# Where VectorE's side work stands in the attention step of a fused transformer block

## The chip, the cores and the metric

The kernel runs on one core of a Trainium2 chip. The metric is the device time of one execution in microseconds (us), as a median of several runs. The profile is of one execution; its times are in us from the span's start unless marked ns. The engines are TensorE (PE in the rows, PEld for its weight loads), VectorE (DVE), ScalarE (ACT), GpSimd (POOL) and SyncE (SP).

## The reference, cut to what matters

The input is 4 x 1024 tokens of 128 features. Three stages follow each other:

```python
x = x + 0.5 * _L0_ffn_ref(_layernorm(x), gate_w, expert_bias, w_up, w_down)
x = x + _L0_attn_ref(_layernorm(x), Wq, bq, Wk, bk, Wv, bv, Wo, bo)
x = x + 0.5 * _L0_ffn_ref(_layernorm(x), gate_w, expert_bias, w_up, w_down)
```

The feed-forward stage is a mixture of 8 experts, of which every token takes two: softmax of the gate logits, the two largest weights, `gelu(x w_up) w_down` of the two experts, their weighted sum, a layer norm over the 128 features, and the addition. The attention is causal and linear, with 16 heads of 64: `relu(q)` and `relu(k)` are each multiplied by a cosine and a sine of the token's place, and the running sums over earlier tokens of `k v` and of `k` give numerator and denominator:

```python
num = jnp.einsum('bhi,bhij->bhj', qc, S_cos) + jnp.einsum('bhi,bhij->bhj', qs, S_sin)
den = jnp.sum(qc * z_cos + qs * z_sin, axis=-1)
out = num / jnp.maximum(den, 1e-06)[..., None]
```

## The kernel before, in words

All 4096 tokens stay in SBUF (`x_tok`). Products are made from fp16 pairs, a high part and the rest (the low part), in three matmuls (`three`, L967 to L969). The program of each engine is written out by hand, in order; semaphores alone tie the engines together, and nothing reorders work.

The attention stage takes the tokens in 8 blocks of 512 (n = 0 to 7, two to a batch) and in each block the heads in 8 pairs (hp = 0 to 7), which makes 64 steps; below a step is named by block and pair, as step 2.0. A step of VectorE is `step_body` in `attention_dve`:

- the scores times the decay table from PSUM (L1257, two halves), for which TensorE's score product (L1043) must be done;
- four links of the running state (L1270);
- the low part of the probabilities (L1274), behind ScalarE's high parts;
- then `beside`, the side work, if this step has any;
- the next step's key features from PSUM (L1232, two halves; waits for TensorE's key projection, L969), the low part of the previous step's output (L1241), denominator, reciprocal and division (L1285, L1288, L1290), for which TensorE's output product must be done;
- the low part of the next step's keys (L1237).

Behind the step of pair 0 stands `add_attention` (L1350), which adds the finished attention of the block before to `x_tok`.

The side work belongs to the neighbouring feed-forward stages. In blocks 1 to 4 pair 0 has `combine` (the weighted sum of the experts' rows and its statistics, L681 to L698) and, from block 2, `ln_low` (L457); pair 3 has `finish_apply` (L705, L710), pair 4 `ln_stats` (L407 to L414), pair 6 `ln_apply` (L426). In blocks 1 to 7 pair 1 has `ln_stats` and pair 2 `ln_apply` for the last stage. In block 5 each pair has up to two pieces of `gating` (L512 to L546), and step 6.0 has `route`.

GpSimd's step (`attention_pool`) is, in order: the low part of the queries (L1376, behind ScalarE's `q_hi`), the low parts of the state (L1379, L1380, behind ScalarE's `s_hi`), and the next step's queries times the trigonometric table (L1358, twice). Behind these stand, by pair: in pair 0 the output bias (L1364, waits for `add_attention`), in pair 1 the power of the layer norm (L419, waits for `ln_stats`), one gather of an expert row block in each step of blocks 0 to 3 (L665, an indirect DMA), the power for `finish_apply` in pair 1 of blocks 1 to 4 (L672), L419 again in pair 4 of blocks 1 to 4, and from step 6.1 two scatters in each step (L636, indirect DMAs).

TensorE's step is: scores, state products, the query projection, the transposed output, the key projections, then (behind the low probabilities) the output product inside the block, then (behind GpSimd's low parts) the product with the state, the value projection, the output projection. In step 5.7 `route_product` follows, which waits for the last piece of gating, and the next step's scores stand behind it.

Of the kernel before, what the change touches and what calls it, by code (L numbers as in the profile page):

```python
# [99 lines left out]
def build(nc, d):  # L100

    with ExitStack() as ctx:
# [318 lines left out]
        def ln_apply(v, r, n):  # L421

            v.wait_ge(ln_rstd, turn(r, n) + 1)
            v.wait_ge(ln_hi, turn(r, n) + 1)
            for t in range(TPB):
                i = nc.vector.tensor_scalar(xn_new[:, t, :], tile_of(x_tok, n, t), mv[:, t, 0:1], rstdh[:, t:t + 1],  # L426
                                            ALU.subtract, ALU.mult)
            i.then_inc(ln_norm, 1)
# [795 lines left out]
        def attention_dve(v):  # L1224
            def k_features(u, hp, s):

                keys = ps_pj[(5 * hp + 3) % 2].rearrange("p (c f) -> p c f", f=DH)
                to = k_trig.rearrange("p (c g f) -> p c g f", g=2, f=DH)
                wait_apart(v, a["pk_done"], s + 1)
                for g in range(2):  # L1230
                    trig = trig_cols[:, g, bass.ds(u * TPB * 2, TPB * 2)].unsqueeze(2).to_broadcast([P, TPB * 2, DH])
                    i = nc.vector.scalar_tensor_tensor(to[:, :, g, :], keys, 0.0, trig, ALU.max, ALU.mult)  # L1232
                i.then_inc(a["k_trig_done"], 1)

            def k_low(s):
                v.wait_ge(a["k_hi_done"], s + 1)
                nc.vector.tensor_tensor(k_lo, k_trig, k_hi, ALU.subtract).then_inc(a["k_lo_done"], 1)  # L1237
# [6 lines left out]
            def ahead(n, u, hp, do):  # L1244

                if hp < NHP - 1:
                    do(u, hp + 1)
                else:
                    if n < NBLK - 1:
                        do(1 - u, 0)  # L1250

            def step_body(n, u, hp):
# [19 lines left out]
                                                                (a["s_ready"], 1))[c])  # L1272
                v.wait_ge(a["probs_hi_done"], 2 * s + 2)
                nc.vector.tensor_tensor(probs_lo, probs, probs_hi, ALU.subtract).then_inc(a["probs_lo_done"], 1)  # L1274
                beside(n, hp)
                ahead(n, u, hp, lambda u_, to: k_features(u_, to, s + 1))
                if hp:
                    out_low(s - 1)
                else:
                    if n > 0:  # L1280
# [10 lines left out]
                                        rden.rearrange("p h c -> p c h").unsqueeze(3).to_broadcast([P, TPB, 2, DH]),  # L1291
                                        ALU.mult).then_inc(a["o32_done"], 1)
                ahead(n, u, hp, lambda u_, to: k_low(s + 1))

            def beside(n, hp):


                if hp == 1:
                    if n > 0:
                        v.wait_ge(a["att_x"], n)  # L1300
                        ln_stats(v, 1, n - 1)
                if hp == 2:
                    if n > 0:
                        ln_apply(v, 1, n - 1)
                if 0 < n <= EARLY:
                    late = EARLY + n - 1
                    if hp == 0:
                        combine(v, late)
                    if hp == 3:
                        finish_apply(v, late)  # L1310
                    if hp == 4:
                        v.wait_ge(f["fin_x"], late + 1)
                        ln_stats(v, 0, late)
                    if hp == 6:
                        ln_apply(v, 0, late)
                if 1 < n <= EARLY + 1 and hp == 0:
                    ln_low(v, EARLY + n - 2)
                if n == 5:
                    for j in ((0,), (), (1, 2), (3, 4), (5, 6), (7,), (8,), (9,))[hp]:
                        gating(v, 2, j)  # L1320
                if n == 6 and hp == 0:
                    route(v, 2)

            nc.vector.memset(v_hi[:, :, DH:VZ], ONE)
            nc.vector.memset(v_lo[:, :, DH:VZ], 0.0).then_inc(a["s_zero"], 1)
# [2 lines left out]
            for b in range(B):  # L1328
# [3 lines left out]
                for u in range(UPB):  # L1332
                    n = b * UPB + u
# [344 lines left out]
```

## Time and profile before

| | |
|---|---|
| time, median of 3 runs | 1274.93 us (1271.83 to 1276.02) |
| the profiled execution's own time, and its span | 1273.48 us, 1271.7 us |
| mean granted TensorE clock | 0.932 |
| busy: PE, DVE, ACT, POOL | 927.5, 1012.0, 708.9, 766.1 us |
| attention stage in the span | about 292 to 1018 us |

The page of the profile gives each engine's busy time, the span in 40 slices, and the groups that cost most. The timeline view lists one engine's instructions in order of time, equal neighbours merged into one row ("x4"): start, duration, engine, line and operation, output<-input, count, and in brackets how long the engine stood idle before the row and what released it. A merged row's duration runs from its first start to its last end.

### The profile page before, as it was taken

To read this page: it belongs to the slowest core of one execution; us is meant where nothing else is said; L and a number is where in the kernel's file an instruction comes from. 1 tells how busy PE (TensorE), PEld (TensorE's weight loads), DVE (VectorE), ACT (ScalarE), POOL (GpSimd) and SP (SyncE) were. 2 spreads that over 40 slices of the span, in tenths; PEclk is the share of its full clock that TensorE was granted. 3 is DMA by queue.
4 is the path that set the end of the run, shared out by engine and by line. 5 is a ranking of instruction groups with operands and counts; after the bars stand their busy time and mean duration, and the time that the engine had idled before them with its cause. 6 is when DMAs were issued, how large, how long until landed. Compare 5 with 4: busy or idle time off the path is not lost.

```text
span 1271.7 us, 32918 instructions
## 1 busy us (share of the span) xinstructions
PE 927.5 (73%) x12872; PEld 749.5 (59%) x12872; DVE 1012.0 (80%) x2109; ACT 708.9 (56%) x1014; POOL 766.1 (60%) x635
## 2 busy tenths in 40 slices
PE   3303988878988878878878887877988878849800
PEld 3303977766766656656656665655766657838700
DVE  7887776987888898888899888899888858628933
ACT  2112756657766666666656675755767646727600
POOL 2178736707867657657655555547887820767264
PEclk9999999989999899999999999999999979969965
DMA  9322424410000000000000000000000012334231
GB/s 338 120 110 79 141 68 110 105 43 6 8 9 8 8 6 8 8 6 8 8 6 2 2 2 2 3 1 14 14 14 14 16 49 68 101 94 123 77 94 52
DMA packets 69508, 61.77 MB, mean 49 GB/s; under 512 B 8304, under 2 KB 60016, under 8 KB 69104
## 3 DMA queue, kind: packets, MB, share of 16 engines
q1 hardware_dynamic: 60448, 42.64, 10.9%
q0 software_dynamic: 8192, 16.79, 4.2%
q8 instruction: 109, 1.79, 0.6%
q10 hardware_dynamic: 720, 0.23, 0.1%
q14 instruction: 39, 0.32, 0.1%
HBM read 30.80 MB, written 28.84 MB: 47 GB/s over the span
## 4 chain that ended last, share of the span: by engine, by line
DVE 25%; PE 25%; POOL 22%; issue 16%; ACT 10%; DMA 1%; DVEq 0%; POOLq 0%; ACTq 0%; SPq 0%
POOL xs L636 8%; POOL arena_a L1376 5%; DVE arena_a L1232 4%; ACT arena_c L1153 3%; PE bank L1043 3%; PE bank L967 3%; POOL arena_a L1358 3%; DVE arena_c L828 3%; DVE arena_b L1274 3%; POOL arena_b L665 2%; DVE xn_new L426 2%; PE bank L968 2%; PE bank L969 2%; POOL arena_c L1380 2%; PE bank L742 2%
## 5 line engine op out<-in xcount | busy, mean ns | idle before, releaser
L636 POOL DMA_INDIRECT xs<-xhl,slot_idx x128 | 155.2, 1213 | 97.5 <-issue 57.0
L803 ACT ACTIVATE arena_c<-bank,s_pre 128x1024 f32<-128x1024 f32 x92 | 102.3, 1112 | 165.1 <-PE bank L744 159.8
L1376 POOL TENSOR_TENSOR arena_a<-arena_a 128x1024 f16<-128x1024 f32 x64 | 139.7, 2184 | 54.9 <-ACT arena_a L1153 54.3
L1358 POOL TENSOR_TENSOR arena_a<-arena_b,trig_rows 128x512 f32<-128x512 f32 x128 | 160.0, 1270 | 8.6 <-issue 8.6
L1153 ACT ACTIVATE arena_c<-arena_a 128x1024 f16<-128x1024 f32 x64 | 67.6, 1057 | 162.4 <-DVE arena_a L1232 162.4
L757 PE MATMUL bank<-wdn_hi,arena_c 128*128 x736 | 130.4, 221 | 32.4 <-DVE arena_c L828 32.4
L665 POOL DMA_INDIRECT arena_b<-ys,slot_idx x96 | 108.7, 1132 | 68.0 <-DMA ys<-arena_b 40.3
L828 DVE SCALAR_TENSOR_TENSOR arena_c<-arena_c,s_h 128x1024 f16<-128x1024 f32 x92 | 125.1, 1359 | 22.2 <-ACT arena_c L808 20.2
L758 PE MATMUL bank<-wdn_hi,arena_c 128*128 x736 | 130.4, 221 | 0.0
L759 PE MATMUL bank<-wdn_lo,arena_c 128*128 x736 | 130.4, 221 | 0.0
L1153 ACT ACTIVATE arena_b<-arena_b 128x512 f16<-128x512 f32 x128 | 80.0, 625 | 62.5 <-DVE arena_b L1257 62.5
L1257 DVE TENSOR_TENSOR arena_b<-bank,decay 128x512 f32<-128x512 f32 x128 | 82.5, 686 | 38.5 <-PE bank L1043 37.9
L1379 POOL TENSOR_TENSOR arena_c<-arena_c 128x130 f16<-128x130 f32 x64 | 33.9, 530 | 123.2 <-ACT arena_c L1202 123.2
L1274 DVE TENSOR_TENSOR arena_b<-arena_b 128x1024 f16<-128x1024 f32 x64 | 93.1, 1454 | 18.7 <-ACT arena_b L1153 18.6
L808 ACT ACTIVATE arena_c<-arena_c,s_h 128x1024 f16<-128x1024 f32 x92 | 105.7, 1149 | 3.0
L742 PE MATMUL bank<-arena_b,wup_hi 128*128 128x256 f16 x368 | 104.2, 283 | 0.8
L743 PE MATMUL bank<-arena_b,wup_hi 128*128 128x256 f16 x368 | 104.1, 283 | 0.0
L744 PE MATMUL bank<-arena_b,wup_lo 128*128 128x256 f16 x368 | 104.1, 283 | 0.0
L967 PE MATMUL bank<-wo_hi,arena_c 128*128 128x128 f16 x256 | 49.5, 228 | 66.7 <-DVE arena_c L1241 66.7
L1147 ACT ACTIVATE arena_b<-bank,bq_kept 128x512 f32<-128x512 f32 x128 | 87.3, 682 | 16.4 <-PE bank L969 15.9
L1232 DVE SCALAR_TENSOR_TENSOR arena_a<-bank,trig_cols 128x512 f32<-128x512 f32 x128 | 82.3, 683 | 16.0 <-PE bank L969 15.2
L757 PEld LDWEIGHTS bank<-wdn_hi,arena_c 128*128 128x128 f16 x736 | 72.9, 99 | 35.6 <-issue 34.5
(227 smaller groups left out, 3717.6 us busy)
## 6 DMA issues: line engine op xcount, KB each, us to landing
arena_b<-xs SPq DMA_DIRECT2D x92, 128.0 KB
ys<-arena_b SPq DMA_DIRECT2D x92, 128.0 KB
xs<-arena_c SPq DMA_DIRECT2D x2, 3072.0 KB, 18.0
arena_a<-in_w_up SPq DMA_DIRECT2D x1, 2048.0 KB, 14.0
arena_b<-in_w_down SPq DMA_DIRECT2D x1, 2048.0 KB, 14.1
xs<-xhl,slot_idx POOLq DMA_INDIRECT x128, 2.3
out_x<-x_tok SPq DMA_DIRECT2D x8, 256.0 KB, 2.7
arena_b<-ys,slot_idx POOLq DMA_INDIRECT x96
```

The source lines that it names most:

```text
L636: nc.gpsimd.indirect_dma_start(d["xs"][half], bass.IndirectOffsetOnAxis(slot_idx[:, half, choice, t:t + 1], axis=0), xhl[:, half, t, :], N ...
L665: nc.gpsimd.indirect_dma_start(rows_of(q)[:, t, choice, :], None, d["ys"][half], bass.IndirectOffsetOnAxis(slot_idx[:, half, choice, at:at ...
L742: nc.tensor.matmul(dst, w_hi, x_hi, start=True, stop=False)
L757: nc.tensor.matmul(dst, hi, w_hi, start=(c + s == 0), stop=False, skip_group_check=True)
L758: nc.tensor.matmul(dst, lo, w_hi, start=False, stop=False, skip_group_check=True)
L759: i = nc.tensor.matmul(dst, hi, w_lo, start=False, stop=(c + s == CH), skip_group_check=True)
L828: nc.vector.scalar_tensor_tensor(h_lo[G % 4], h32[G % 2], s_h[:, 0:1], h_hi[G % 4], ALU.mult, ALU.subtract).then_inc(f["lo_done"], 1)
L1153: nc.scalar.activation(dst, src, ACT.Copy, scale=scale).then_inc(done, 1)
L1232: i = nc.vector.scalar_tensor_tensor(to[:, :, g, :], keys, 0.0, trig, ALU.max, ALU.mult)
L1274: nc.vector.tensor_tensor(probs_lo, probs, probs_hi, ALU.subtract).then_inc(a["probs_lo_done"], 1)
L1358: i = nc.gpsimd.tensor_tensor(q_trig[h], q_relu[h], trig_rows[:, bass.ds(u * BLK, BLK)], ALU.mult)
L1376: nc.gpsimd.tensor_tensor(q_lo, arena_a[:, 0:2 * BLK], q_hi, ALU.subtract).then_inc(a["q_lo_done"], 1)
```

## The change

`beside` is called at the end of `step_body`, behind the low part of the next step's keys (L1237), and no longer behind the low part of the probabilities (L1274). `route` of step 6.0 alone stays at the old place. `add_attention` still follows the whole step. No instruction is added or taken away, and the programs of TensorE, ScalarE, GpSimd and SyncE are word for word the same.

```diff
                 nc.vector.tensor_tensor(probs_lo, probs, probs_hi, ALU.subtract).then_inc(a["probs_lo_done"], 1)
-                beside(n, hp)
+                if n == 6 and hp == 0:
+                    route(v, 2)
                 ahead(n, u, hp, lambda u_, to: k_features(u_, to, s + 1))
...
                 ahead(n, u, hp, lambda u_, to: k_low(s + 1))
+                beside(n, hp)
...
                     for j in ((0,), (), (1, 2), (3, 4), (5, 6), (7,), (8,), (9,))[hp]:
                         gating(v, 2, j)
-                if n == 6 and hp == 0:
-                    route(v, 2)
```

VectorE's program around step 2.0, before: from the low probabilities (L1274) over `combine` and `ln_low` to the key features.

```order
L1274 TENSOR_TENSOR arena_b<-arena_b 128x1024
L681 TENSOR_SCALAR zt<-xhl,w 128x128 x4
L686 SCALAR_TENSOR_TENSOR zt<-xhl,w,zt 128x128 x4
L691 BN_STATS fst<-zt 128x6 x4
L695 BN_AGGR fmv<-fst 128x2 x4
L698 TENSOR_SCALAR fvar<-fmv 128x4
L457 SCALAR_TENSOR_TENSOR xT_lo<-xT,xT_hi 128x512
L1232 SCALAR_TENSOR_TENSOR arena_a<-bank,trig_cols 128x8x64 x2
L1241 TENSOR_TENSOR arena_c<-bank,arena_c 128x512
```

The same work of VectorE now, from the low part of the keys (L1237) over the end of step 2.0 into step 2.1.

```order
L1237 TENSOR_TENSOR arena_c<-arena_a,arena_c 128x1024
L681 TENSOR_SCALAR zt<-xhl,w 128x128 x4
L686 SCALAR_TENSOR_TENSOR zt<-xhl,w,zt 128x128 x4
L691 BN_STATS fst<-zt 128x6 x4
L695 BN_AGGR fmv<-fst 128x2 x4
L698 TENSOR_SCALAR fvar<-fmv 128x4
L457 SCALAR_TENSOR_TENSOR xT_lo<-xT,xT_hi 128x512
L1350 SCALAR_TENSOR_TENSOR x_tok<-bank,s_att,x_tok 128x512
L1257 TENSOR_TENSOR arena_b<-bank,decay 128x512 x2
L1270 SCALAR_TENSOR_TENSOR arena_c<-bank,arena_c 128x130 x4
L1274 TENSOR_TENSOR arena_b<-arena_b 128x1024
```

`combine` and `ln_low` have moved from behind L1274 to behind L1237, and now stand ahead of `add_attention` (L1350), for which GpSimd's L1364 waits.

VectorE's program in step 2.1, before: `ln_stats` between the low probabilities and the key features.

```order
L1270 SCALAR_TENSOR_TENSOR arena_c<-bank,arena_c 128x130 x4
L1274 TENSOR_TENSOR arena_b<-arena_b 128x1024
L407 BN_STATS st<-x_tok 128x6 x4
L411 BN_AGGR mv<-st 128x2 x4
L414 TENSOR_SCALAR var<-mv 128x4
L1232 SCALAR_TENSOR_TENSOR arena_a<-bank,trig_cols 128x8x64 x2
```

The end of step 2.1 on VectorE now, and the start of step 2.2.

```order
L1237 TENSOR_TENSOR arena_c<-arena_a,arena_c 128x1024
L407 BN_STATS st<-x_tok 128x6 x4
L411 BN_AGGR mv<-st 128x2 x4
L414 TENSOR_SCALAR var<-mv 128x4
L1257 TENSOR_TENSOR arena_b<-bank,decay 128x512 x2
L1270 SCALAR_TENSOR_TENSOR arena_c<-bank,arena_c 128x130 x4
L1274 TENSOR_TENSOR arena_b<-arena_b 128x1024
```

L414, for which GpSimd's L419 waits, is now the last instruction of step 2.1 and no longer stands in its middle.

## Rows read from the trace of the kernel before

**Rows 1.** Timeline of VectorE, step 0.7 without side work and step 1.0's start.

```profile
358.28 1.29 DVE L1257 TENSOR_TENSOR arena_b<-bank,decay 128x512 f32<-128x512 f32 x2 [0.60 <-PE bank L1043]
...
362.93 1.29 DVE L1232 SCALAR_TENSOR_TENSOR arena_a<-bank,trig_cols 128x512 f32<-128x512 f32 x2 [0.58 <-PE bank L969]
...
365.83 1.34 DVE L1237 TENSOR_TENSOR arena_c<-arena_a,arena_c 128x1024 f16<-128x1024 f32 x1
367.76 1.29 DVE L1257 TENSOR_TENSOR arena_b<-bank,decay 128x512 f32<-128x512 f32 x2 [0.60 <-PE bank L1043]
```

**Rows 2.** Timeline of VectorE, first instruction of steps 2.0 to 2.7.

```profile
464.17 1.29 DVE L1257 TENSOR_TENSOR arena_b<-bank,decay 128x512 f32<-128x512 f32 x2
...
480.58 1.29 DVE L1257 TENSOR_TENSOR arena_b<-bank,decay 128x512 f32<-128x512 f32 x2 [1.11 <-PE bank L1043]
...
492.04 1.29 DVE L1257 TENSOR_TENSOR arena_b<-bank,decay 128x512 f32<-128x512 f32 x2 [0.32 <-PE bank L1043]
...
503.09 1.29 DVE L1257 TENSOR_TENSOR arena_b<-bank,decay 128x512 f32<-128x512 f32 x2 [0.34 <-PE bank L1043]
...
516.70 1.29 DVE L1257 TENSOR_TENSOR arena_b<-bank,decay 128x512 f32<-128x512 f32 x2 [1.20 <-PE bank L1043]
...
528.69 1.29 DVE L1257 TENSOR_TENSOR arena_b<-bank,decay 128x512 f32<-128x512 f32 x2 [0.77 <-PE bank L1043]
...
538.91 1.29 DVE L1257 TENSOR_TENSOR arena_b<-bank,decay 128x512 f32<-128x512 f32 x2 [0.69 <-PE bank L1043]
...
549.94 1.29 DVE L1257 TENSOR_TENSOR arena_b<-bank,decay 128x512 f32<-128x512 f32 x2 [0.34 <-PE bank L1043]
```

**Rows 3.** Timeline of VectorE, inside steps 2.0 and 2.1.

```profile
466.75 1.23 DVE L1274 TENSOR_TENSOR arena_b<-arena_b 128x1024 f16<-128x1024 f32 x1
467.89 2.70 DVE L681 TENSOR_SCALAR zt<-xhl,w 128x128 f32<-128x128 f32 x4
...
478.72 0.75 DVE L1350 SCALAR_TENSOR_TENSOR x_tok<-bank,s_att,x_tok 128x512 f32<-128x512 f32 x1
...
486.54 1.15 DVE L414 TENSOR_SCALAR var<-mv 128x4 f32<-128x4 f32 x1
```

**Rows 4.** Timeline of GpSimd, steps 2.0 and 2.1.

```profile
469.24 2.48 POOL L1358 TENSOR_TENSOR arena_a<-arena_b,trig_rows 128x512 f32<-128x512 f32 x2
479.64 1.27 POOL L1364 TENSOR_TENSOR x_tok<-x_tok,bo_row 128x512 f32<-128x512 f32 x1 [7.92 <-DVE x_tok L1350]
481.06 0.99 POOL L665 DMA_INDIRECT xhl<-ys,slot_idx  x1
482.06 2.15 POOL L1376 TENSOR_TENSOR arena_a<-arena_a 128x1024 f16<-128x1024 f32 x1
```

**Rows 5.** Timeline of VectorE, the last two blocks of the program.

```profile
1256.90 1.11 DVE L705 TENSOR_SCALAR zt<-zt,fmv,frstdh 128x128 f32<-128x128 f32 x4 [5.89 <-POOL frstdh L672]
1258.05 0.69 DVE L710 TENSOR_TENSOR x_tok<-x_tok,zt 128x512 f32<-128x512 f32 x1
1258.85 0.87 DVE L681 TENSOR_SCALAR zt<-arena_b,w 128x128 f32<-128x128 f32 x4
...
1262.25 0.17 DVE L698 TENSOR_SCALAR fvar<-fmv 128x4 f32<-128x4 f32 x1
```

**Rows 6.** Timeline of GpSimd, around the end of step 0.7.

```profile
368.05 2.15 POOL L1376 TENSOR_TENSOR arena_a<-arena_a 128x1024 f16<-128x1024 f32 x1
```

**Rows 7.** Timeline of VectorE, step 6.2.

```profile
869.89 7.10 DVE L1274 TENSOR_TENSOR arena_b<-arena_b 128x1024 f16<-128x1024 f32 x1 [0.24 <-ACT arena_b L1153]
```

**Rows 8.** Timeline of GpSimd, step 6.2.

```profile
869.17 0.95 POOL L636 DMA_INDIRECT xs<-xhl,slot_idx  x1 [0.30 <-issue]
870.14 2.14 POOL L1376 TENSOR_TENSOR arena_a<-arena_a 128x1024 f16<-128x1024 f32 x1
...
876.06 1.82 POOL L636 DMA_INDIRECT xs<-xhl,slot_idx  x1 [0.17 <-issue]
```

**Rows 9.** Stretches, behind step 1.0's `combine`: us; busy (instructions) PE, PEld, DVE, ACT, POOL; PEclk.

```profile
378.50:385.00 6.50, 5.05 (x52) 4.32 (x53) 5.32 (x10) 3.46 (x5) 1.88 (x2) 0.50 0.00 0
```

## The prediction, made before the change was run

> **What bounds the kernel now.** I read the page first, then the attention stage step by step in VectorE's timeline, then GpSimd's timeline beside it. The attention stage is a loop in which VectorE is seldom idle. A step without side work shows where it waits: 0.60 us ahead of L1257 for TensorE's scores, 0.58 ahead of L1232 for TensorE's key projection [rows 1]. From the start of L1257 to the end of L1237 such a step takes 365.83 + 1.34 - 358.28 = 8.89 us, and with the wait for the scores 9.48. Both waits have one origin: ScalarE, which turns the halves of L1257 into high parts and between them empties the banks that the projections need. So neither goes by itself.
>
> A step with side work is longer by less than the work, since the work fills the 0.58, and L1232 then never waits. The eight steps of block 2 run 16.41, 11.46, 11.05, 13.61, 11.99, 10.22, 11.03 us and on [rows 2]. The waits ahead of L1257 stay where the work stands in the middle: 0.32 to 1.20 [rows 2].
>
> The second thing to see is that the side work is dear where it stands. The four L681 of step 2.0 take 2.70 us [rows 3] beside GpSimd's L1379, L1380 and L1358, which end at 469.24 + 2.48 = 471.72 [rows 4]; with GpSimd silent the same form takes 0.87, the four L705 1.11, and a whole `combine` 1262.25 + 0.17 - 1258.85 = 3.57 [rows 5]. L414 takes 1.15 [rows 3] against 0.17 for its like, L698 [rows 5]. VectorE's instructions with two inputs in SBUF, and these scalings, wait for GpSimd's. Where the side work stands decides which GpSimd instruction it meets, and that is what the change alters most.
>
> **What the move does to one step.** Nothing is added or removed; the sum is over lengths of steps. First, every step with a piece before it loses the wait for the scores and a short one ahead of L1274, since TensorE and ScalarE run ahead during the piece. Step 2.0, whose scores stood ready, shows this state: L1274 starts 466.75 - 464.17 = 2.58 after L1257, without a wait [rows 2, 3]. It keeps the 0.58, which no work fills now. I take 8.65 to the end of L1237, a quarter less than 8.89 (an estimate, from the smaller part of the 0.60). Swapping one wait for the other is worth about nothing by itself; the gains and losses are in what GpSimd does.
>
> **Pair 0, blocks 1 to 4.** GpSimd stands still during the moved `combine`: its L1364 waits for L1350, which now follows. So the piece takes 3.57, L457 0.6 (taken as L710, 0.69 less the overlap), L1350 0.66: 8.65 + 4.83 = 13.4 against 16.41. Gain 3.0, four times: 12.0.
>
> **Pair 3.** In blocks 1 to 3 GpSimd's gather follows L1358, then L1376, which ends 368.05 + 2.15 - 367.17 = 3.03 after L1237 [rows 1, 6]. The L705 fit ahead of L1376, L710 stands behind it: 8.65 + 3.03 + 0.69 = 12.4 against 13.61. Gain 1.25, four times: 5.0.
>
> **Pair 4.** GpSimd has passed its gather and waits for L414, so L414 loses 1.15 - 0.17 = 0.98; the 0.77 ahead of step 2.5 goes, a quarter us goes ahead of L1274, 0.58 comes: 1.4. Against it stands TensorE's clock. Behind step 1.0's `combine`, after TensorE had stood still, the granted clock was 0.50, the 1.2 GHz level, for 6.5 us [rows 9]. The moved `finish_apply` leaves TensorE idle about as long as before, and the slow stretch now meets the key projection. Bounds 0 and 2; I take 0.5. Gain 0.9, four times: 3.6.
>
> **Pair 6.** `ln_apply` costs 1.11, ahead of L1376: 8.89 + 1.11 = 10.0 against 11.03, three times 1.0. Block 4 has no gathers, L1376 follows L1237 at once and holds three of the four: 1.0 lost. Together 2.0. Pairs 5 and 7 start with everything ready: 0.2 each, 1.6.
>
> **Pair 1, where the price is.** L1364 starts 0.17 after L1350's end (479.47), L1376 2.59 after it [rows 3, 4]. Before, TensorE's late scores (1.11) kept VectorE behind GpSimd. Now L1257 starts at L1350's end, L1376 comes 2.67 into the step, and L1274 arrives at 2.58, in the last tenth of the gather, with L1376, L1379, L1380 and L1358 queued behind it. From one side: L1274 waits for L1376 alone, to 4.8; the step takes 12.3 with some slow clock, 0.8 more than 11.46. From the other: step 6.2. There L1274 arrived at 869.89, 0.23 before an indirect DMA ended (869.17 + 0.95), and took 7.10 us [rows 7, 8]: it got in only when GpSimd paused, at 876.06 - 0.17 = 875.89, after a run of 5.75 [rows 8]. In pair 1 the run would end at 2.67 + 5.75 = 8.4, L1274 at 9.5, L1237 near 13.8, with a slow clock 14.6, `ln_stats` 1.4 behind: 16, or 4.5 lost. Behind L1274 are queued the key features, the division and so TensorE's scores: all is late by it. I take 4.5, since row 869.89 is the nearest; three blocks: 13.5. Block 4 has no gather: 0.3.
>
> On this the Trainium skill speaks too, on the page "SBUF — State Buffer", "Who interferes with whom": VectorE and GpSimd share one port pair, whoever starts first holds it for the whole instruction, and the other blocks until it ends. By that rule L1274 would wait for one instruction. The L681 beside GpSimd's run agree with it, the 7.10 us do not. By the rule the sum is the first rival's.
>
> **Pair 2.** GpSimd's L419 waits for L414, now the end of pair 1. So L419, gather, L672 and L1376 run from the step's start: three of about 1.0 (as the 0.99 of L665) and 2.15 [rows 4], and the state's low parts come at 6.8 or, with L1274 let in between, 8. That is 2 later than TensorE's output needs them. L1274 arrives just after L672 has started. Bounds: 0, and 4.5 as in pair 1; I take 2.0, since the L681, which also arrive at an instruction's start, got in. Three blocks: 6.0; block 4 without a gather 0.3.
>
> **Blocks 5 to 7.** The gating pieces meet L1376 (2.15) right behind L1237: nothing covers it in pairs 5 and 7, where in 5.7 TensorE's `route_product` and the scores also stand behind it: 4.3 lost, and 0.8 in pairs 2 to 4, against 2.6 gained by `ln_stats` and the swap. Net 2.5 lost, bounds 0 and 6. Blocks 6 and 7 gain 0.85 each by `ln_stats`: 1.7.
>
> **Sum.** 12.0 + 5.0 + 3.6 + 2.0 + 1.6 - 13.8 - 6.3 - 2.5 + 1.7 = 3.3 us gained. Behind the stage the last feed-forward follows in the same order, so it passes to the end whole. The profiled execution took 1273.48 (span 1271.7, 1.8 around it), so 1270.2; the median is 1.45 above it: 1271.6, forecast 1271.
>
> **The rivals.**
> *No lockout.* L1274 waits for one GpSimd instruction each time: pair 1 costs 2.4 + 0.3 in place of 13.8, gain 14.4, time 1260. For it: the L681 got in between back-to-back instructions. Against it: the 7.10 us [rows 7].
> *Lockout in pair 2 as well.* A slower outcome, by one mechanism: L414 at the end of pair 1 starts GpSimd's longest run when step 2 starts, and L1274 is shut out until L1358's end. Three blocks lose 2.5 more, block 4 3.0, so 3.3 gained becomes 7.2 lost: 1282. It decides when L1274 arrives while L665 is not yet through, a tenth of a us earlier than I reckon.
> *Nothing but a swap.* GpSimd holds the moved pieces as long at the end as in the middle, and is not late for pairs 1 and 2: 1275. For it: L1376's 2.15 stand there. Against it: L1364 and L419 wait for these very pieces.
>
> **Chances and range.** Forecast 0.50 (own range 1262 to 1279, from the bounds of the clock and block 5), no lockout 0.24, lockout in both 0.21, swap 0.05. The range of 1256 to 1283 leaves 2 in 10 out. What a measurement can tell from no change is 0.3%, 3.8 us. Faster: half of the forecast's, nearly all of the first rival's: 0.47; same: 0.15 + 0.02 + 0.07 + 0.04 = 0.28; slower: 0.25.
>
> **What would show it.** Right: pair 0 of blocks 1 to 4 near 13.4; L705 and `ln_apply` near 1.1 in blocks 1 to 3; L414 at 0.17; L1274 of steps 1.1, 2.1 and 3.1 at 6 to 7 us while L1274 of 1.2, 2.2 and 3.2 takes 1.5 to 2.5; L1232 waiting 0.58 in steps behind a piece. Wrong: no L1274 over 3 us in pair 1 (then 1260); L1274 over 5 us in pair 2 too (then slower); or `combine` still at 6 us, because GpSimd did not wait for L1350.

## The result, and the profile after

The changed kernel takes 1292.6 us (median of 10 runs, 1284.43 to 1297.44) beside 1274.25 (1269.14 to 1277.37, 10 runs) of the kernel before on the same chip: 1.0146 times as long, 95% interval 1.0119 to 1.0174. Forecast were 1271 and a range of 1256 to 1283. The prediction was wrong, and in the sign: it had 3 us gained.

Lengths of steps below run from the start of L1257 in one step to its start in the next, as in the prediction. From step 0.0 to step 7.7 the profiled executions differ by 16.0 us; what lies ahead of the stage is the same code in all kernels here, and its end alone moved by up to 3.7 us between them (first L1257 at 289.4 to 293.1 us). So causes are read from the stage, verdicts from the ratios. Steps also differ between profiles where no edit touched them: pair 4 over blocks 1 to 4 was 2.0 and 2.6 us shorter in two kernels that leave its piece in the middle, and blocks 6 and 7 together ran from 0.2 us shorter to 2.7 longer in six kernels that leave them as before. So a difference of a us or two is read as a cause only where the time of an instruction shows it.

In the page's groups (line, engine, operation, shapes and count; busy time in us and mean ns of one; idle time ahead of them and its releaser), after:

```profile
L1274 DVE TENSOR_TENSOR arena_b<-arena_b 128x1024 f16<-128x1024 f32 x64 | 111.6, 1743 | 10.2 <-ACT arena_b L1153 10.0
...
L1257 DVE TENSOR_TENSOR arena_b<-bank,decay 128x512 f32<-128x512 f32 x128 | 82.2, 684 | 20.1 <-PE bank L1043 19.5
```

and before:

```profile
L1257 DVE TENSOR_TENSOR arena_b<-bank,decay 128x512 f32<-128x512 f32 x128 | 82.5, 686 | 38.5 <-PE bank L1043 37.9
...
L1274 DVE TENSOR_TENSOR arena_b<-arena_b 128x1024 f16<-128x1024 f32 x64 | 93.1, 1454 | 18.7 <-ACT arena_b L1153 18.6
```

The wait for the scores (L1257) fell by 18.4 us, to half; the prediction had it gone behind every moved piece. L1274 took 18.5 us more in the same 64 instructions. It does no more work, so it was held: below, an instruction is called held when its row is longer than the 1.23 us (L1274) or 1.11 us (the four L426 or L705) that it takes undisturbed.

Timeline of VectorE after, the first L1257 of steps 2.0 to 2.7 and what was held in them (from L1275 on its lines stand one higher than before, L1286 for L1285). The first row is from step 1.2, the last two are from steps 3.2 and 4.2:

```profile
399.87 3.93 DVE L1274 TENSOR_TENSOR arena_b<-arena_b 128x1024 f16<-128x1024 f32 x1 [0.23 <-ACT arena_b L1153]
...
468.48 1.29 DVE L1257 TENSOR_TENSOR arena_b<-bank,decay 128x512 f32<-128x512 f32 x2
...
477.06 0.86 DVE L681 TENSOR_SCALAR zt<-xhl,w 128x128 f32<-128x128 f32 x4
...
481.80 1.28 DVE L1257 TENSOR_TENSOR arena_b<-bank,decay 128x512 f32<-128x512 f32 x2
...
484.27 7.08 DVE L1274 TENSOR_TENSOR arena_b<-arena_b 128x1024 f16<-128x1024 f32 x1
...
497.89 1.28 DVE L1257 TENSOR_TENSOR arena_b<-bank,decay 128x512 f32<-128x512 f32 x2
...
500.37 1.23 DVE L1274 TENSOR_TENSOR arena_b<-arena_b 128x1024 f16<-128x1024 f32 x1
...
506.87 0.23 DVE L1286 TENSOR_SCALAR arena_c<-bank,s_eps 128x8 f32<-128x8 f32 x1 [2.81 <-PE bank L969]
...
509.26 3.76 DVE L426 TENSOR_SCALAR xn_new<-x_tok,mv,rstdh 128x128 f32<-128x128 f32 x4
512.95 1.28 DVE L1257 TENSOR_TENSOR arena_b<-bank,decay 128x512 f32<-128x512 f32 x2
...
522.27 2.94 DVE L705 TENSOR_SCALAR zt<-zt,fmv,frstdh 128x128 f32<-128x128 f32 x4
...
525.86 1.28 DVE L1257 TENSOR_TENSOR arena_b<-bank,decay 128x512 f32<-128x512 f32 x2
...
530.97 1.29 DVE L1232 SCALAR_TENSOR_TENSOR arena_a<-bank,trig_cols 128x512 f32<-128x512 f32 x2 [1.41 <-PE bank L969]
...
536.41 0.17 DVE L414 TENSOR_SCALAR var<-mv 128x4 f32<-128x4 f32 x1
536.49 1.28 DVE L1257 TENSOR_TENSOR arena_b<-bank,decay 128x512 f32<-128x512 f32 x2
...
539.14 1.78 DVE L1274 TENSOR_TENSOR arena_b<-arena_b 128x1024 f16<-128x1024 f32 x1
...
546.98 1.29 DVE L1257 TENSOR_TENSOR arena_b<-bank,decay 128x512 f32<-128x512 f32 x2 [0.69 <-PE bank L1043]
...
555.70 3.70 DVE L426 TENSOR_SCALAR xn_new<-x_tok,mv,rstdh 128x128 f32<-128x128 f32 x4
559.32 1.27 DVE L1257 TENSOR_TENSOR arena_b<-bank,decay 128x512 f32<-128x512 f32 x2
...
610.49 1.11 DVE L426 TENSOR_SCALAR xn_new<-x_tok,mv,rstdh 128x128 f32<-128x128 f32 x4
...
695.98 2.94 DVE L1274 TENSOR_TENSOR arena_b<-arena_b 128x1024 f16<-128x1024 f32 x1
```

GpSimd beside it, steps 1.2, 2.1, 2.2, 2.6 and 4.2:

```profile
400.14 2.12 POOL L1376 TENSOR_TENSOR arena_a<-arena_a 128x1024 f16<-128x1024 f32 x1
...
482.06 1.27 POOL L1364 TENSOR_TENSOR x_tok<-x_tok,bo_row 128x512 f32<-128x512 f32 x1 [6.00 <-DVE x_tok L1350]
483.48 0.99 POOL L665 DMA_INDIRECT xhl<-ys,slot_idx  x1
484.48 2.14 POOL L1376 TENSOR_TENSOR arena_a<-arena_a 128x1024 f16<-128x1024 f32 x1
486.57 0.43 POOL L1379 TENSOR_TENSOR arena_c<-arena_c 128x130 f16<-128x130 f32 x1
486.96 0.86 POOL L1380 TENSOR_TENSOR arena_c<-arena_c 128x390 f16<-128x390 f32 x1
487.79 2.47 POOL L1358 TENSOR_TENSOR arena_a<-arena_b,trig_rows 128x512 f32<-128x512 f32 x2
498.07 1.05 POOL L419 TENSOR_TENSOR rstdh<-var,minus_half 128x4 f32<-128x4 f32 x1 [7.81 <-DVE var L414]
...
502.49 2.12 POOL L1376 TENSOR_TENSOR arena_a<-arena_a 128x1024 f16<-128x1024 f32 x1
...
504.94 0.86 POOL L1380 TENSOR_TENSOR arena_c<-arena_c 128x390 f16<-128x390 f32 x1
...
554.84 1.79 POOL L665 DMA_INDIRECT xhl<-ys,slot_idx  x1
556.65 2.14 POOL L1376 TENSOR_TENSOR arena_a<-arena_a 128x1024 f16<-128x1024 f32 x1
...
695.71 2.13 POOL L1376 TENSOR_TENSOR arena_a<-arena_a 128x1024 f16<-128x1024 f32 x1
```

Five things are to be seen. Step 2.0 fell from 16.41 [rows 2] to 481.80 - 468.48 = 13.32 us; the L681 take 0.86 in place of 2.70 [rows 3], GpSimd being silent until L1364. In step 2.1 L1274 arrives 0.21 before L1376 starts and ends at 491.35, behind the last of L1358 (490.26): the whole run of five instructions (L1358 is two) went first, and the step grew from 11.46 [rows 2] to 16.09. In step 2.2 L1274 is free (1.23), but GpSimd's run, which waits for L414, brings the state's low parts only at 504.94 + 0.86 = 505.80, so L1286 waits 2.81 for TensorE; then the four L426 take 3.76 beside L665 and L1376. In step 2.6 the L426 take 3.70 again, and the step grew from 11.03 [rows 2] to 559.32 - 546.98 = 12.34 us. And the same step can go another way in another block: in step 1.2 L1274 took 3.93 us, and in step 3.2 the four L426 took 1.11, since the gather had ended at 610.35 and L1376 started only at 611.58.

### The profile page after: what moved, and what is told of

Same layout as the page of the kernel before. It is cut to its first block, busy times and chain, and to the rows that moved or that the text cites. A ratio compares the mean times of both kernels' runs of the same rounds, so it can differ in the third digit from the quotient of the medians.

```text
span 1289.6 us, 32923 instructions
## 1 busy us (share of the span) xinstructions
PE 941.7 (73%) x12872; PEld 757.8 (59%) x12872; DVE 1009.6 (78%) x2109; ACT 710.4 (55%) x1014; POOL 768.5 (60%) x635
## 3 DMA queue, kind: packets, MB, share of 16 engines
q8 instruction: 109, 1.79, 0.6%
## 4 chain that ended last, share of the span: by engine, by line
DVE 26%; POOL 26%; PE 24%; issue 15%; ACT 6%; DMA 1%; DVEq 0%; POOLq 0%; SPq 0%; ACTq 0%
POOL xs L636 9%; POOL arena_a L1376 6%; POOL arena_a L1358 3%; PE bank L967 3%; DVE arena_c L1237 3%; PE bank L969 3%; DVE arena_c L828 3%; PE bank L968 3%; POOL arena_b L665 2%; POOL arena_c L1380 2%; DVE arena_a L1232 2%; DVE arena_b L1274 2%; ACT arena_b L1147 2%; PE bank L742 2%; PE bank L744 2%
## 5 line engine op out<-in xcount | busy, mean ns | idle before, releaser
L1358 POOL TENSOR_TENSOR arena_a<-arena_b,trig_rows 128x512 f32<-128x512 f32 x128 | 160.0, 1270 | 8.3 <-issue 8.3
L1376 POOL TENSOR_TENSOR arena_a<-arena_a 128x1024 f16<-128x1024 f32 x64 | 137.5, 2149 | 23.6 <-ACT arena_a L1153 22.8
L665 POOL DMA_INDIRECT arena_b<-ys,slot_idx x96 | 108.7, 1132 | 68.1 <-DMA ys<-arena_b 40.5
L1274 DVE TENSOR_TENSOR arena_b<-arena_b 128x1024 f16<-128x1024 f32 x64 | 111.6, 1743 | 10.2 <-ACT arena_b L1153 10.0
L1379 POOL TENSOR_TENSOR arena_c<-arena_c 128x130 f16<-128x130 f32 x64 | 34.8, 544 | 132.3 <-ACT arena_c L1202 132.1
L1232 DVE SCALAR_TENSOR_TENSOR arena_a<-bank,trig_cols 128x512 f32<-128x512 f32 x128 | 82.3, 684 | 37.1 <-PE bank L969 37.0
L1257 DVE TENSOR_TENSOR arena_b<-bank,decay 128x512 f32<-128x512 f32 x128 | 82.2, 684 | 20.1 <-PE bank L1043 19.5
L727 PE MATMUL bank<-ident_h,arena_b 128*128 128x128 f16 x368 | 37.9, 229 | 67.3 <-DMA arena_b<-xs 42.0
```

What stands on the lines that cost most here:

```text
L665: nc.gpsimd.indirect_dma_start(rows_of(q)[:, t, choice, :], None, d["ys"][half], bass.IndirectOffsetOnAxis(slot_idx[:, half, choice, at:at ...
L1358: i = nc.gpsimd.tensor_tensor(q_trig[h], q_relu[h], trig_rows[:, bass.ds(u * BLK, BLK)], ALU.mult)
L1376: nc.gpsimd.tensor_tensor(q_lo, arena_a[:, 0:2 * BLK], q_hi, ALU.subtract).then_inc(a["q_lo_done"], 1)
```

## The experiments

Main theory: the loss is VectorE held behind GpSimd (L1274 behind the run in pair 1, called the lockout below; L426 behind gather and L1376), and GpSimd late in pair 2. Rival one, the clock: TensorE stood at 0.50, its lower level, for 92.1 us of the stage in 19 stretches, before for 58.0 in 12. Rival two: GpSimd is merely late wherever it waits for a moved piece, and no instruction's arrival matters.

The runs together. Ratios are to the kernel before on the same chip, with 95% intervals; the other columns are us against the profile of before: the stage (step 0.0 to 7.7), and pairs 0 to 4 and 6 over blocks 1 to 4.

| kernel | median | ratio | stage | pair 0 | 1 | 2 | 3 | 4 | 6 |
|---|---|---|---|---|---|---|---|---|---|
| changed kernel | 1292.6 | 1.0146 (1.0119-1.0174) | +16.0 | -12.3 | +14.1 | +10.9 | -4.2 | -6.5 | +4.5 |
| pair 0 alone | 1277.0 | 1.0044 (1.0027-1.0060) | +3.6 | -12.5 | +15.1 | 0.0 | +0.4 | -2.0 | 0.0 |
| pairs 3, 4 alone | 1267.2 | 0.9965 (0.9948-0.9981) | -6.6 | +0.1 | +1.1 | 0.0 | -3.4 | -5.3 | 0.0 |
| pair 6 alone | 1275.5 | 1.0024 (1.0009-1.0039) | +6.7 | -0.5 | +0.3 | 0.0 | 0.0 | -0.2 | +4.5 |
| pair 6, no gather beside it | 1277.1 | 1.0038 (1.0020-1.0055) | +3.6 | +2.2 | +1.1 | 0.0 | +0.1 | -0.6 | +2.1 |
| gather first | 1273.1 | 1.0021 (1.0000-1.0043) | +1.3 | -11.8 | -2.1 | +11.7 | -3.0 | -6.2 | +4.5 |
| gather, power first | 1270.1 | 0.9979 (0.9961-0.9997) | -2.4 | -11.8 | -1.9 | +6.3 | -4.5 | -6.0 | +4.5 |
| gather first, pair 1 mid | 1268.7 | 0.9979 (0.9963-0.9995) | -2.3 | -11.8 | +0.4 | +4.7 | -4.3 | -6.4 | +4.5 |
| two spare L1270 | 1295.1 | 1.0173 (1.0148-1.0199) | +18.1 | -12.2 | +14.2 | +13.2 | -4.5 | -6.3 | +4.5 |
| five spare L1270 | 1276.7 | 1.0026 (1.0001-1.0050) | +0.9 | -12.5 | +1.0 | +8.6 | -3.7 | -6.5 | +4.5 |
| busy TensorE | 1288.8 | 1.0138 (1.0115-1.0161) | +11.4 | -12.2 | +10.1 | +9.0 | -3.7 | -6.3 | +4.5 |
| before, gather first | 1274.5 | 1.0020 (1.0001-1.0040) | +5.7 | 0.0 | -2.2 | +5.7 | +1.0 | -2.6 | 0.0 |
| pairs 0, 3, 4, gather first | 1254.4 | 0.9860 (0.9837-0.9884) | -17.3 | -12.2 | +0.4 | 0.0 | -3.4 | -6.3 | 0.0 |

### One piece at a time

`beside` stands in the middle as before, but at the end where a condition, `late_piece`, holds:

```diff
+                if not late_piece(n, hp):
+                    beside(n, hp)
                 ahead(n, u, hp, lambda u_, to: k_features(u_, to, s + 1))
...
                 ahead(n, u, hp, lambda u_, to: k_low(s + 1))
-                beside(n, hp)
+                if late_piece(n, hp):
+                    beside(n, hp)
```

**Pair 0 alone** (`1 <= n <= EARLY and hp == 0`; `EARLY` is 4).

> Of the change only pair 0's pieces in blocks 1 to 4 (combine, and the low part behind it) stand at the end; all others stand in the middle as before. Main theory (GpSimd's run holds VectorE's L1274): pair 0 gains 12.3 us over its four steps as in the changed kernel, and pair 1 loses as there, with L1274 of steps 1.1, 2.1 and 3.1 at about 7 us, because GpSimd's bias addition follows L1350 and so its run of four starts as pair 1 starts: some +14, less the 4 by which pair 1's own piece no longer stands at its end; pair 2 near its length before. Net 0 to 2 us lost: 1274 to 1276. Rival, the clock (TensorE's slow stretches make the loss wherever a piece stands at the end): pair 1 loses only a part, L1274 short, and the gain of pair 0 stays: 1262 to 1266. Rival, a late GpSimd without a port: L1274 short, but the state's low parts late, pair 1 loses 4 to 8: 1266 to 1270.

The price sits where the theory has it. L1274 of steps 1.1, 2.1 and 3.1 is held, though pair 1's piece is back in the middle:

```profile
478.15 7.08 DVE L1274 TENSOR_TENSOR arena_b<-arena_b 128x1024 f16<-128x1024 f32 x1
```

Pair 1 lost 15.1, not some 10: the piece's new place had not cost the 4 us in pair 1 that the expectation took off, and the time, 1277.0, lies a us above the range. Moving `combine` alone gains nothing: 1.0044.

**Pairs 3 and 4 alone** (`hp in (3, 4)`).

> Of the change only the pieces of pairs 3 and 4 in blocks 1 to 4 (finish_apply and the statistics behind it) stand at the end. Main theory: each step's gain or loss belongs to what GpSimd does beside it, so these two keep what they gained in the changed kernel, 4.2 and 6.5 us over four steps, and give 1.0 back in pair 5: about 9.7 gained, 1264 to 1266. Rival, the clock: the gains seen in pairs 3 and 4 were only work moved across step borders and come back behind them, as slow stretches of TensorE or as longer waits in pair 5: 1271 to 1275.

Pairs 3 and 4 keep 3.4 and 5.3 of their gains, with 1.03 back in pair 5; this is less than 9.7 in the sum, and the time lies between the two forecasts. Pair 5's 0.28 a step is there in every run with pair 4's piece at the end: L419, released by L414, now stands ahead of L1376, which meets L1274 (539.14, 1.78 above).

**Pair 6 alone** (`hp == 6`).

> Of the change only the piece of pair 6 in blocks 1 to 4 (ln_apply) stands at the end. The prediction had it at 2.0 us gained: 1272. Main theory: the second L426 arrives while GpSimd's indirect DMA runs and is held through it and L1376 behind it, about 2.9 us; pair 6 loses 4.4 over four steps as in the changed kernel, and pair 7 up to 2.6 more behind it: 1278 to 1281. Rival (pair 6 lost only through what pairs 1 to 4 had made late): L426 as before, 1272 to 1275.

Pair 6 lost 4.47, as in the changed kernel. Pair 7 behind it lost nothing in the sum (-0.1; three steps 0.3 shorter, one 0.8 longer), so this piece by itself doesn't bring the 2.6 of the changed kernel.

**Pair 6 without a gather beside it.** The same, and GpSimd issues pair 6's gather in pair 7:

```diff
-                        if n < EARLY:
-                            gather(g, EARLY + n, (hp,))
+                        if n < EARLY and hp != 6:
+                            gather(g, EARLY + n, (6, 7) if hp == 7 else (hp,))
```

> Only the piece of pair 6 in blocks 1 to 4 at the end, as in the run that moved this piece alone, and the gather of pair 6 issued in pair 7 together with that one's, so that in blocks 1 to 3 no gather stands beside L426. Main theory (the gather and L1376 behind it hold the second L426, 2.93 us): L426 falls to the 2.15 us of block 4, held by L1376 alone, and pair 6 loses 0.5 a step in place of 1.3: 2.3 us gained in pair 6 of blocks 1 to 3; what two gathers cost in pair 7 is open, 0 to 3: 1271 to 1276. Rival (the gather doesn't hold L426, which was the reading in the prediction; L1376 holds it whenever it comes): L426 stays at 2.9.

L426 and GpSimd in step 1.6 of this kernel (L1382 is L1376):

```profile
450.30 2.92 DVE L426 TENSOR_SCALAR xn_new<-x_tok,mv,rstdh 128x128 f32<-128x128 f32 x4
```

```profile
450.46 2.16 POOL L1382 TENSOR_TENSOR arena_a<-arena_a 128x1024 f16<-128x1024 f32 x1 [1.17 <-ACT arena_a L1153]
```

The four take 2.92 in place of 3.70 and pair 6 loses 0.5 a step, as in block 4. So the gather holds L426 too. The Trainium skill has on the page "SBUF — State Buffer", "Who interferes with whom", that VectorE's scalings can take the ports it shares with GpSimd, and that a DMA from GpSimd's queue needs them for its descriptors; the 1.79 us of L665 beside L426 in step 2.6, for 0.99 in step 2.1, agree. The time, 1277.1, lies a us above the expected range: the second gather of pair 7 makes GpSimd's L1376 later, and it holds L1274 of steps 1.0 to 4.0 (1.55 to 1.93 us), which are 0.3 to 0.8 us longer.

### The lockout of pair 1

**Gather first.** The changed kernel, but pair 0's gather stands ahead of the bias addition:

```diff
+                        if n < EARLY and hp == 0:
+                            gather(g, EARLY + n, (hp,))
                         if hp == 0:
                             if n > 0:
                                 add_bias(n - 1)
...
-                        if n < EARLY:
+                        if n < EARLY and hp > 0:
                             gather(g, EARLY + n, (hp,))
```

> The changed kernel whole, but GpSimd issues the gather of pair 0 ahead of its bias addition, so that the indirect DMA runs while VectorE is in combine and no longer ends just as L1274 of pair 1 arrives. Main theory: with the gather gone from pair 1's start L1274 meets the run at another point and is not shut out through it; L1274 of 1.1, 2.1 and 3.1 drops from 7.1 to under 4 us, pair 1 falls from +4.8 us a step to between 0 and +1, as in block 4, which has no gather: 11 to 14 us gained, 1278 to 1281. Rival, a late GpSimd without a port: the state's low parts come at the same time, since the bias addition still waits for L1350 and only about 1 us leaves the run in front of them, so 3 us gained at most: 1289 or more. Rival, the clock: nothing of this changes how long TensorE stands still at the end of pair 0; 1287 to 1292.

Step 2.1, VectorE and then GpSimd:

```profile
476.66 2.23 DVE L1274 TENSOR_TENSOR arena_b<-arena_b 128x1024 f16<-128x1024 f32 x1
```

```profile
475.68 2.12 POOL L1376 TENSOR_TENSOR arena_a<-arena_a 128x1024 f16<-128x1024 f32 x1
477.90 1.29 POOL L1379 TENSOR_TENSOR arena_c<-arena_c 128x130 f16<-128x130 f32 x1
```

L1274 now arrives 0.98 into L1376, gets in as that ends, and it is L1379 that waits (1.29 for 0.43). Pair 1 went from +14.1 to -2.1; 14.7 us in the stage, above the 11 to 14 expected. The time, 1273.1, is below that range too, and both rivals, at 1287 and more, fall for pair 1. Pair 2 kept its loss.

**More work, less time.** The changed kernel, with spare copies of a state update ahead of L1270 in pair 1 of blocks 1 to 3, two of them and then five:

```diff
+                    if c == 0 and hp == 1 and 0 < n < EARLY:
+                        for j in range(2):
+                            nc.vector.scalar_tensor_tensor(spare[...], ps_st[:, :, 0:VZ], CORE, src, ALU.mult, ALU.add)
```

> The changed kernel with more work on VectorE: in pair 1 of blocks 1 to 3 two more L1270 (state updates into spare memory that nobody reads) stand ahead of the first one, some 0.65 us. GpSimd's order is that of the changed kernel. Main theory (an instruction that arrives ahead of L1376's start, in the gather's last fifth of a us, is shut out through the whole run, and one that arrives after L1376's start waits for L1376 alone): L1274 of steps 1.1, 2.1 and 3.1 now arrives some 0.4 us after L1376's start and takes about 2.9 us in place of 7.1; pair 1 gets shorter by 3 to 4 us a step in spite of the added work: 1278 to 1284. Rival, the clock, and rival, a late GpSimd: neither looks at when L1274 arrives, so three steps get longer by 0.65: 1292 to 1296.

Missed. Step 2.1 with two (L1271 the spare ones, L1279 is L1274, L1381 is L1376):

```profile
485.42 0.48 DVE L1271 SCALAR_TENSOR_TENSOR spare<-bank,arena_c 128x130 f32<-128x130 f32 x2
...
487.06 6.70 DVE L1279 TENSOR_TENSOR arena_b<-arena_b 128x1024 f16<-128x1024 f32 x1
```

```profile
486.91 2.13 POOL L1381 TENSOR_TENSOR arena_a<-arena_a 128x1024 f16<-128x1024 f32 x1
```

Two moved L1274 by only 0.37 us (487.06 - 484.22 = 2.84 behind its step's start, for 2.47). It arrived 487.06 - 486.91 = 0.15 us after L1376's start and was shut out all the same. The theory's border was wrong, and the time, 1295.1, lies in the rivals' range, though pair 1 got no longer by the added work (+14.2 for +14.1). In step 4.2 of the changed kernel, where no gather stands ahead of L1376, L1274 arrived 695.98 - 695.71 = 0.27 after, and waited for L1376 alone. So, with five:

> The changed kernel with five spare L1270 in place of two ahead of the first one, in pair 1 of blocks 1 to 3. With two, L1274 arrived 0.17 us after L1376's start and was still shut out through the run (6.70 us), so the border isn't L1376's start; in step 4.2 of the changed kernel it arrived 0.27 after L1376's start and got in at L1376's end (2.94). Main theory, with the border between 0.17 and 0.27: five bring L1274 some 0.7 to 0.8 after L1376's start; it takes about 2.5 us, and pair 1 loses 3 us a step less than in the changed kernel though it has 1 us more work in it: 1279 to 1284. Rival (whatever arrives in pair 1's run is shut out, and only the gather's place decides): L1274 takes 5 to 6.5 us, the time is 1293 to 1298.

```profile
478.63 1.08 DVE L1271 SCALAR_TENSOR_TENSOR spare<-bank,arena_c 128x130 f32<-128x130 f32 x5
...
480.88 2.46 DVE L1279 TENSOR_TENSOR arena_b<-arena_b 128x1024 f16<-128x1024 f32 x1
```

```profile
480.11 2.14 POOL L1381 TENSOR_TENSOR arena_a<-arena_a 128x1024 f16<-128x1024 f32 x1
482.20 1.44 POOL L1384 TENSOR_TENSOR arena_c<-arena_c 128x130 f16<-128x130 f32 x1
```

1.08 us of useless work in each of three steps made the stage 16.0 - 0.9 = 15.1 us shorter (1276.7 us in place of 1292.6, each on its own chip), with GpSimd's order untouched. So when L1274 arrives decides the 14 us of pair 1. The gain was larger than expected, 4.4 a step in pair 1 and 0.8 in pair 2 behind it.

**Busy TensorE.** The changed kernel, with 14 products that nobody reads while TensorE waits for the held L1274:

```diff
+                if hp == 1 and 0 < n < EARLY:
+                    pe.wait_ge(a["q_evac"], 3 * s + 6)
+                    for _ in range(14):
+                        nc.tensor.matmul(ps_pj[(5 * hp + 9) % 2], xT_hi[:, 0:P], xT_hi[:, 0:BLK], start=True, stop=True, ...)
                 pe.wait_ge(a["probs_lo_done"], s + 1)
```

> The changed kernel with 14 products on TensorE that nobody reads (128x512, into the bank that the value projection overwrites next) in pair 1 of blocks 1 to 3, ahead of the output product that waits for L1274. They fill TensorE's idle 4.5 us. Main theory (the lockout is the price, the slow clock behind it a small part): the granted clock behind the lockout is 1.00 in place of 0.50, the output product runs in half the time, 1.3 us a step less and as much again in the projection behind it: 1286 to 1291. Rival, the clock (27 us more at half clock in the changed kernel are what made it slow): 10 us or more come back: 1276 to 1283.

Stretches of step 1.1 under the lockout and behind it (us; busy PE, PEld, DVE, ACT, POOL; granted clock), the changed kernel and then this one:

```profile
385.40:390.10 4.70, 0.28 (x3) 0.01 (x1) 4.70 (x2) 0.00 (x0) 3.60 (x4) 0.50 0.00 0
390.20:395.20 5.00, 5.00 (x68) 4.72 (x69) 3.81 (x7) 1.54 (x2) 0.00 (x0) 0.50 0.00 0
```

```profile
385.20:390.00 4.80, 3.63 (x16) 1.39 (x14) 4.80 (x2) 0.00 (x0) 3.68 (x5) 0.90 0.00 0
390.00:395.00 5.00, 4.96 (x101) 4.30 (x102) 4.90 (x13) 3.09 (x4) 0.00 (x0) 1.00 0.00 0
```

Behind an idle TensorE the clock stayed at its lower level through 5 us of full work; with work in the gap it stood at 1.00. L1274 was held as before (7.09 in step 1.1), and 4.6 us of the stage came back, with 74.7 us at the lower level in place of 92.1. So the slow clock behind the lockout is some 4 to 5 us of the lockout's price, not the cause. The kernel with five spare updates has as much slow clock, 74.6 us, and stands at +0.9. (Where the expectation has 27 us more at half clock, the stage has 92.1 - 58.0 = 34.1.)

### Pair 2

**Gather and power first**: as the gather first, and in pair 1 the gather and L672 ahead of L419. **Pair 1 in the middle**: as the gather first, but `late_piece` leaves out `hp == 1` in blocks 1 to 4.

```diff
-                        if n < EARLY and hp == 0:
+                        if n < EARLY and hp < 2:
                             gather(g, EARLY + n, (hp,))
...
+                        if 0 < n <= EARLY and hp == 1:
+                            finish_power(g, EARLY + n - 1)
                         if hp == 1:
                             if n > 0:
                                 ln_power(g, 1, n - 1)
-                        if n < EARLY and hp > 0:
+                        if n < EARLY and hp > 1:
                             gather(g, EARLY + n, (hp,))
-                        if 0 < n <= EARLY and hp == 1:
-                            finish_power(g, EARLY + n - 1)
```

> The changed kernel whole, with GpSimd's order altered in two places: pair 0's gather ahead of the bias addition, and in pair 1 the gather and L672 (the end of the power) ahead of L419. The first alone took away the lockout of pair 1; pair 2 still lost 3.5, 4.0 and 2.4 us a step in blocks 1 to 3 and 1.8 in block 4. Theory A (pair 2's loss is GpSimd's late run behind L414: the state's low parts come after TensorE needs them): with about 2 us of the run issued while VectorE is still in pair 1, pair 2 of blocks 1 to 3 falls to about block 4's +1.8, some 4 us in all: 1268 to 1270. Rival B (it is the port: L1274 held behind GpSimd): L1274 of pair 2 was already under 2 us, so nothing changes: 1272 to 1274. Rival C (L672 or the gather now collides with L414 or L1237 in pair 1): pair 1 loses a us a step: 1274 to 1277.

> The changed kernel with pair 0's gather first, and with the piece of pair 1 (L414 and its line of statistics) back in the middle in blocks 1 to 4; all other pieces at the end. Theory A (L414 at the end of pair 1 releases GpSimd's run only when pair 2 starts): pair 2 loses its 11.7 us down to the part of its own piece, 0 to 2 in all, while pair 1, which was 2.1 under its length before, gives back up to 4: net 6 to 10 gained on the kernel with the gather first alone, 1263 to 1267. Rival B (pair 2 loses through its own piece, ln_apply, standing at its end): pair 2 stays near +11 and pair 1 gives back: 1273 to 1277.

Pair 2 fell from +11.7 to +6.3 by issuing the gather and L672 ahead of L419, as theory A had it, and to +4.7 when L414 stood early. So 7.0 of the 11.7 go with GpSimd's lateness behind L414. The 4.7 left (1.4 in each of blocks 1 to 3, 0.5 in block 4) are pair 2's own piece, which the second expectation had at 0 to 2, and so it missed; step 2.2 of the second kernel:

```profile
493.61 3.77 DVE L426 TENSOR_SCALAR xn_new<-x_tok,mv,rstdh 128x128 f32<-128x128 f32 x4
```

That is pair 6's 3.70 again, with the same gather and L1376 beside it. But the two losses don't simply add. Where GpSimd is late enough, L1376 starts behind the four L426 and they take 1.11: so in step 3.2 of the changed kernel, in step 1.2 with the gather first (401.50 against 400.41 to 401.52), and in steps 1.2 to 3.2 with five spare updates, where a step of pair 2 lost 2.3 all the same.

### A control, and the pieces that gain

**Before with the gather first**:

> The kernel before with nothing but pair 0's gather ahead of GpSimd's bias addition (blocks 1 to 3). A control: in the kernel before no L1274 of pair 1 is held, so if the gather's place is worth something only through the lockout, the time stays within 0.3% of before, 1269 to 1275; if the gather's place by itself gains (a shorter run of GpSimd behind combine), 1262 to 1268, and then part of what the gather first gave the changed kernel was not the lockout.

Inside its range: the gather's place gains nothing in the kernel before. It moved 2.2 us out of pair 1 and 5.7 into pair 2: in steps 2.2 and 3.2 L1376 now held L1274 (2.04 and 2.05 us), and the four L426, in the middle there, took 3.71 and 3.72 us in place of 2.76 beside L1379, L1380 and L1358. So L426 can take 3.7 us without a gather too.

**Pairs 0, 3 and 4 at the end, gather first**:

> Only the pieces of pairs 0, 3 and 4 in blocks 1 to 4 at the end, all others in the middle, and pair 0's gather ahead of the bias addition. If each pair's loss or gain is its own, as the port theory has it: pair 0 gains 12, pairs 3 and 4 gain 8.7, pair 5 gives back 1.0, pair 1 between 0 and -2: some 20 us gained, 1251 to 1255. Rival (the gains are partly taken back by TensorE's clock or by waits that come up elsewhere, as pairs 3 and 4 alone gave 5.2 in the median where 9.7 were expected): 1257 to 1264.

1254.4 us, inside the main range, and 0.986 of before (0.9837 to 0.9884): faster than both kernels. The first L1257 of steps 2.1 and 2.2, and L1274 of 2.1:

```profile
471.04 1.28 DVE L1257 TENSOR_TENSOR arena_b<-bank,decay 128x512 f32<-128x512 f32 x2
...
473.51 2.23 DVE L1274 TENSOR_TENSOR arena_b<-arena_b 128x1024 f16<-128x1024 f32 x1
...
482.46 1.29 DVE L1257 TENSOR_TENSOR arena_b<-bank,decay 128x512 f32<-128x512 f32 x2 [0.31 <-PE bank L1043]
```

Step 2.1 takes 11.42 us, its length before [rows 2], while pair 0 keeps its gain: the moves add up once no L1274 is shut out.

## Why the prediction was wrong, by its own steps

The sum said 3.3 gained; the stage lost 16.0. Term by term, in us gained:

| term | forecast | measured |
|---|---|---|
| pair 0 | +12.0 | +12.3 |
| pair 3 | +5.0 | +4.2 |
| pair 4 | +3.6 | +6.5 |
| pair 6 | +2.0 | -4.5 |
| pairs 5, 7 | +1.6 | -3.7 |
| pair 1 | -13.8 | -14.1 |
| pair 2 | -6.3 | -10.9 |
| block 5 | -2.5 | -3.7 |
| blocks 6, 7 (and the rest) | +1.7 | -2.1 |

**What held.** Pair 0: 13.4 us a step forecast, 13.32 in step 2.0. Pair 1: L1274 was shut out in just the three steps named, 16.0 us forecast for the step, 16.09 in step 2.1; the runs with five spare updates and with the gather first show that it was this. The mechanism was taken from one instance of the kernel before [rows 7, 8], and it is the largest single loss. The choice of 4.5 over 0.8 us rested on that one row, and luck had a part in it: in step 1.2, with L672 and no gather ahead of L1376, L1274 arrived 0.27 us before L1376 and got in behind L1379 (3.93 us). The Trainium skill's rule on the page "SBUF — State Buffer", "Who interferes with whom", by which a started instruction keeps the other engine out until it ends, agrees with the 2.23 and 2.46 us above and not with the 7.08: there the gather and five instructions went before VectorE.

**What failed, first and largest: `ln_apply`.** The prediction had pair 6's at 1.11 us "ahead of L1376" and pair 2's not at all. It looked at where L1376 stands and gave the gather ahead of it no price; in the trace before, the four L426 had met L1379, L1380 and L1358 (2.76 us in step 2.6) and no gather. They took 3.70 and 3.76: the second of four came while the gather ran and waited for it and for L1376 (in step 2.6 from 555.96 to 558.89; L1376 ended at 558.79). In pair 6 that is 2.0 + 4.5 = 6.5 us, shown by the runs with pair 6 alone and without its gather. Pair 2 lost 4.6 more than forecast, 3.5 of it in steps 1.2 and 2.2, with L426 at 3.76 (and L1274 held in 1.2), and 1.5 in step 4.2, with L426 at 2.92 and L1274 at 2.94. Together this is 11 of the 19.3 between forecast and stage. Pair 3's L705 failed likewise (2.94 for 1.11 in step 2.3, 3.70 in steps 1.3 and 3.3), but cost little, since the sum had L710 wait for L1376 anyway: 12.8 to 13.1 us for these steps, 12.4 forecast.

**Second: pairs 5 and 7**, 5.3 us. A gain was taken from steps that "start with everything ready". In pair 5 GpSimd's power, which the move of L414 brings there, puts L1376 on L1274 (1.1 us in all, also where pairs 3 and 4 alone were moved). In pair 7 it is TensorE's clock that goes with the loss. The nine kernels with pair 6's piece at the end have 36 such steps in blocks 1 to 4: the 10 in which the granted clock stayed at 1.00 are 0.3 shorter than before, the 26 in which it stood at 0.50 for a part (0.83 or 0.84 over the step) are 0.4 to 0.8 longer. No run changes the clock there by itself, so the cause is read from the traces.

**Smaller.** GpSimd's lateness in pair 2 was sized about rightly: 2.0 a step forecast, 1.6 lost in step 3.2, where L426 took its 1.11. That pair 2's L1274 would take 1.5 to 2.5 us came out in no step (3.93, 1.23, 1.23). Pair 4 gained more than reckoned: step 2.4 is 536.49 - 525.86 = 10.63 long, 1.36 less than 11.99 [rows 2] where 0.9 was forecast. TensorE's clock did cost there (0.72 granted from 526 to 532 us, L1232 waiting 1.41 us for the forecast 0.58); but L1274 started 2.47 us into the step and no longer 3.47, where a quarter of a us had been reckoned. (Pair 4 was shorter by 2.0 and 2.6 in two kernels that leave its piece alone, so part of its 6.5 may not be the move's.) Blocks 5 to 7 lost 5.0 more than forecast, most of it in steps 5.3, 5.5, 5.7 and 6.0 (1.4 to 2.3 each); the 2.1 of blocks 6 and 7 are no more than these differ by themselves, and no run takes block 5 apart.

**The rivals.** A lockout in pair 2 as well (1282) was nearest in time and wrong in mechanism: L1274 of step 2.2 was free, 1.23 us; only step 1.2 had 3.93. No lockout (1260) is what the gather first brings about, but with the other losses it comes to 1273. Neither priced the L426, so the range left them out too.

## What to carry to other kernels

When a piece moves on one of two engines that hold each other, price each of its instructions against every instruction of the other engine that now stands beside it, indirect DMAs among them, and not only against the longest; and test the pieces one by one, since here some gained and some lost under one edit. Where a long run of the other engine starts just as an instruction arrives, change the run's order so that the two don't meet there, rather than reckon with a tenth of a us. A price seen once in the trace before, on another step, was the best guide here to the largest loss.

## What the runs showed of the hardware that was not expected

- An arrival 0.15 us after the start of GpSimd's L1376 was shut out through four more instructions (6.70 us), one 0.27 after it, in a step without a gather, waited for L1376 alone (2.94), and so did those 0.77 and 0.98 after it (2.46 and 2.23). The arrival alone doesn't settle it: in step 7.7 of the kernel before L1274 arrived 0.88 after L1376's start and got in only behind L1379 and L1380 (3.55), while in the kernel with no gather beside pair 6 it arrived 0.87 after and got in behind L1376 (2.44). What decides, no run tells.
- Four L426 or L705 that started 0.84 to 0.87 us into GpSimd's gather, with L1376 behind it, took 3.70 to 3.77 us in 54 of 55 cases of blocks 1 to 4 over all kernels. The one other, step 3.2 with the gather first, took 1.10 at the same distance (592.67; gather 591.83 to 593.67). Why it went free, no run tells.
- 1.08 us of added work on VectorE in each of three steps took 15.1 us off the stage.
